# A four-batch transformer tower on one core: pieces weighed in pairs, table-given homes, a new merge table

**Profiler page.** How to read it: one execution, slowest core, us unless ns; L and a number is a source line. 1 busy time by engine, 2 the same in 40 slices (tenths; PEclk the granted TensorE clock), 3 DMA queues, 4 the chain that set the end, 5 groups by cost and what they waited for, 6 DMA issues and landing times.

```text
span 604.5 us, 8748 instructions
## 1 busy us (share of the span) xinstructions
PE 542.0 (90%) x3356; PEld 223.2 (37%) x3356; DVE 367.9 (61%) x682; ACT 272.6 (45%) x343; POOL 195.8 (32%) x130
## 2 busy tenths in 40 slices
PE   0588989999979899999999999999999999799787
PEld 0212333434553433344334422335433324345332
DVE  3335658977656968666778854452776747482431
ACT  0245434337736432686334453676453335425133
POOL 6688220020220521104113960003827005608310
PEclk9999899989967999989999999899999999899879
DMA  1941132200210540003100220000003000000002
GB/s 23 197 94 18 17 63 47 35 1 2 50 33 2 126 95 3 1 1 109 35 1 2 74 70 1 0 1 4 0 20 122 1 1 2 1 2 0 18 1 53
DMA packets 16289, 20.03 MB, mean 33 GB/s; under 512 B 8972, under 2 KB 10028, under 8 KB 16112
## 3 DMA queue, kind: packets, MB, share of 16 engines
q1 hardware_dynamic: 15224, 18.42, 13.1%
q0 software_dynamic: 1024, 1.05, 0.9%
HBM read 13.48 MB, written 1.26 MB: 24 GB/s over the span
## 4 chain that ended last, share of the span: by engine, by line
PE 67%; DVE 12%; POOL 6%; ACT 4%; issue 4%; SPq 4%; DMA 2%; POOLq 0%; DVEq 0%; ACTq 0%
PE sums_ps L890 16%; PE slot L861 11%; PE slot L1044 7%; PE sums_ps L913 6%; PE slot L972 5%; PE slot L994 4%; POOL hs L440 4%; SPq L369 3%; PE slot L1079 3%; PE slot L868 2%; PE slot L1094 2%; PE slot L876 2%; PE slot L936 2%; DVE mx L693 2%; PE slot L1095 2%
## 5 line engine op out<-in xcount | busy, mean ns | idle before, releaser
L693 DVE TENSOR_REDUCE mx<-slot 128x2 f32<-128x1024 f32 (+3 forms) x80 | 87.2, 1116 | 31.4 <-PE slot L899 15.9
L433 POOL TENSOR_TENSOR rstd<-veps,minus_half 128x8 f32<-128x8 f32 (+1 forms) x20 | 41.0, 2049 | 193.4 <-DVE veps L665 84.9
L861 PE MATMUL slot<-tp,w_s 64*128 64x512 f32 (+1 forms) x320 | 90.8, 650 | 1.7 <-DVE ql L772 1.2
L543 ACT ACTIVATE work<-slot 128x1024 f32<-128x1024 f32 (+1 forms) x80 | 72.3, 938 | 35.0 <-PE slot L899 22.7
L758 DVE TENSOR_TENSOR work<-work,slot 128x1024 f32<-128x1024 f32 x48 | 58.6, 1221 | 47.4 <-ACT work L561 43.5
L561 ACT ACTIVATE work<-slot 128x1024 f32<-128x1024 f32 x48 | 49.0, 1024 | 81.6 <-PE slot L861 81.5
L890 PE MATMUL sums_ps<-work,w 128*64 128x512 f32 x256 | 70.8, 643 | 0.0
L463 POOL TENSOR_TENSOR gx<-gx,tp 128x512 f32<-128x512 f32 x32 | 41.5, 1322 | 85.4 <-DMA gx<-gate_rows 55.3
L474 POOL TENSOR_TENSOR sums<-sums,work 128x1024 f32<-128x1024 f32 x24 | 58.3, 2427 | 5.5 <-ACT work L582 4.0
L1044 PE MATMUL slot<-gx,w_s 64*128 64x512 f32 (+1 forms) x256 | 51.1, 609 | 4.8 <-DVE ka L778 1.8
L972 PE MATMUL slot<-ks,qs 48*128 48x512 f32 (+3 forms) x192 | 42.8, 468 | 7.5 <-DMA ks<-rope_a 5.3
(11 more groups left out here) (140 smaller groups left out, 707.3 us busy)
## 6 DMA issues: line engine op xcount, KB each, us to landing
gx<-gate_rows SPq DMA_DIRECT2D x64, 128.0 KB, 3.0
w_s<-in_wcat SPq DMA_DIRECT2D x2, 1042.0 KB, 10.5
qs<-rope_b SPq DMA_DIRECT2D x32, 64.0 KB, 2.4
ks<-rope_b SPq DMA_DIRECT2D x16, 64.0 KB, 2.4
qs<-rope_a SPq DMA_DIRECT2D x16, 64.0 KB, 2.4
out<-hs SPq DMA_DIRECT2D x8, 128.0 KB, 2.2
hs<-in_table,idx POOLq DMA_INDIRECT x32, 2.5
ks<-rope_a SPq DMA_DIRECT2D x8, 64.0 KB, 2.3
```

The lines of the kernel that those rows point to most:

```text
L543: act.activation(dst[:, :, 0:n], slot[:, :, 0:n], ACT.Exp, scale=0.25).then_inc(emptied_by(b, name), 1)
L693: dve.tensor_reduce(mx[:, b % 2, :, heads[0]:heads[0] + n, blk, c], slot[:, :, 0:n * w].rearrange("p g (s w) -> p g s w", s=n), AX.X, ALU. ...
L861: ins = pe.matmul(slot[0:w.shape[1], c, :], w, src[D * c:D * c + D, :], start=True, stop=stop, skip_group_check=True, tile_position=(D * c ...
```

**Starting point.**

| what | value |
|---|---|
| median time (3 runs, 602.03 to 606.67) | 606.42 us |
| profiled execution: own time / span of the profile | 606.45 / 604.5 us |
| PE busy | 542.0 us (90%) |
| DVE / ACT / POOL busy | 367.9 (61%) / 272.6 (45%) / 195.8 us (32%) |
| PE's share of the chain that ended last | 67% (DVE 12%, POOL 6%, ACT 4%) |
| PE busy in 0 to 25 us / 25 to 560 us / 560 to 604 us | 2.5 / 505.1 / 34.4 us |
| mean granted PE clock, 25 to 100 / 100 to 200 / 200 to 500 us | 0.95 / 0.90 / 0.98 |

**Reference program.**

```python
h = take(W.T, x) masked where x == 0
n = layernorm(h); h += softmax(n @ n.T / 8) @ n                      # s1
y = layernorm(h); x2 = y + causal_attention(rmsnorm(y)) @ wo.T       # m2 (maxima), p2
f = rmsnorm(x2);  moe = sum_e gate_e * ((silu(f @ w1[e].T) * (f @ w3[e].T)) @ w2[e].T)
h += x2 + moe                                                        # moe
n = layernorm(h); h += softmax(q(n) @ k(n).T / 8) @ v(n)             # m3 (maxima), s3
n = layernorm(h); h += relu(relu(n @ W1[i] + b1[i]) @ W2[i] + b2[i]) # f5, i = argmax of the router
```

**Patch.** The weighing leaves the steps that fill. Each two pieces of `s1`, `moe`, `s3` and `f5` get a step of their own (`s1w.j`, `moew.j`, `s3w.j`, `f5w.j`) that waits for both pieces and weighs them one after the other; it stands, in the chain, two pieces (`moe`, `f5`) or three (`s1`, `s3`) behind the pair's first. The slot of each task comes from a table (`SLOTS`). The buffers of pieces become eight, and which one a piece gets comes from the plan: the free one that was given back first. `ORDER` is a new string. Small buffers shrink (`stats`, `mxt`), with waits for their reuse, and VectorE waits, before it writes `att`, for the step that last read it. The matmuls, the activations and the elementwise operations on data are the same.

```diff
-LAG = 2
+def with_weighing(stem, n, lag):
+    out, pairs = [], ["%sw.%d" % (stem, j) for j in range(n // 2)]
+    for k in range(n):
+        out.append("%s.%d" % (stem, k))
+        if k >= lag and (k - lag) % 2 == 0:
+            out.append(pairs.pop(0))
+    return out + pairs
-_moe = parts("moe", NM + LAG)
+_moe = with_weighing("moe", NM, 2)
+_moe_gx = _moe.index("moe.3") + 1
-CHAIN = (["gather", "norm1", "x1", "x1T"] + parts("s1", T + LAG)
+CHAIN = (["gather", "norm1", "x1", "x1T"] + with_weighing("s1", T, 3)
...
-         + _gx[:6] + _moe[:4] + _gx[6:] + _moe[4:]
-         + ["mo", "moT", "x4", "x4T", "q3", "k3", "v3"] + parts("m3", T) + ["negm3", "place3"] + parts("s3", T + LAG)
-         + ["c3", "c3T", "x5", "x5T", "lg5", "othT"] + parts("f5", M1 + LAG) + ["out", "outT"])
+         + _gx[:6] + _moe[:_moe_gx] + _gx[6:] + _moe[_moe_gx:]
+         + ["mo", "moT", "x4", "x4T", "q3", "k3", "v3"] + parts("m3", T) + ["negm3", "place3"] + with_weighing("s3", T, 3)
+         + ["c3", "c3T", "x5", "x5T", "lg5", "othT"] + with_weighing("f5", M1, 2) + ["out", "outT"])
...
-    "3333233323")
+    "332333321233323332323222133210133333333332323")
...
+SLOTS = (
+    "01201201201202021021021021021021021212012012012012012021021021012012012010210210210210202021021021021020120102102102"
...
+TASK, _had = {}, [0] * NSLOT
 for _b, _step in PLAN:
     for _i in range(TASKS.get(_step, 0)):
-        TASK[_b, _step, _i] = len(TASK)
+        _slot = int(SLOTS[len(TASK)])
+        TASK[_b, _step, _i] = (len(TASK), _slot, _had[_slot])
+        _had[_slot] += 1
-NWORK = 6
+NWORK = 8
+PIECE_SPANS = [("%s.%d" % (_stem, _k), "%s.%d" % (_stem, _k), "%sw.%d" % (_stem, _k // 2))
+               for _stem, _n in (("s1", T), ("moe", NM), ("s3", T), ("f5", M1)) for _k in range(_n)]
...
+PIECE = places(NWORK, PIECE_SPANS)
...
+            def wait_att_read(b, name):
+                before = [p for p in PLAN[:POS[b, name]] if p[1] in ("x1", "x4", "x5")]
+                if before:
+                    dve.wait_ge(signal[before[-1][1] + "_ready"], before[-1][0] + 1)
...
             def empty(b, step, i=0):
-                n = TASK[b, step, i]
-                if n >= NSLOT:
-                    pe.wait_ge(emptied[n % NSLOT], n // NSLOT)
-                return slots[n % NSLOT]
+                _, slot, had = TASK[b, step, i]
+                if had:
+                    pe.wait_ge(emptied[slot], had)
+                return slots[slot]
...
                 if stem == "moe":
-                    if k >= LAG:
-                        if k == LAG:
-                            claim(b, "moe")
-                        wait_emptied(pe, b, "moe.%d" % (k - LAG), 1)
-                        weigh(b, "moe", NM - 1, "moe.%d" % (k - LAG), w2[:, k - LAG, :])
...
+                if stem == "moew":
+                    if k == 0:
+                        claim(b, "moe")
+                    wait_emptied(pe, b, "moe.%d" % (2 * k), 1)
+                    wait_emptied(pe, b, "moe.%d" % (2 * k + 1), 1)
+                    for n in (2 * k, 2 * k + 1):
+                        weigh(b, "moe", NM - 1, "moe.%d" % n, w2[:, n, :])
...
```

More of the change, by code:

```diff
@@ L84 @@
 _OT0 = WEIGHED_IN[FIRST_HALF[-1]] + 1
-CHAIN = (["gather", "norm1", "x1", "x1T"] + parts("s1", T + LAG)
+CHAIN = (["gather", "norm1", "x1", "x1T"] + with_weighing("s1", T, 3)
          + ["c1", "c1T", "x2", "x2T", "qk", "rope", "qkl", "v"] + parts("m2", N2) + ["mx", "negm", "place"]
          + _p2[:_OT0] + ["ot0"] + _p2[_OT0:] + ["p2w", "ot1", "otT", "yT", "wo", "x3", "x3T", "router", "top2", "gates", "gwT"]
-         + _gx[:6] + _moe[:4] + _gx[6:] + _moe[4:]
-         + ["mo", "moT", "x4", "x4T", "q3", "k3", "v3"] + parts("m3", T) + ["negm3", "place3"] + parts("s3", T + LAG)
-         + ["c3", "c3T", "x5", "x5T", "lg5", "othT"] + parts("f5", M1 + LAG) + ["out", "outT"])
+         + _gx[:6] + _moe[:_moe_gx] + _gx[6:] + _moe[_moe_gx:]
+         + ["mo", "moT", "x4", "x4T", "q3", "k3", "v3"] + parts("m3", T) + ["negm3", "place3"] + with_weighing("s3", T, 3)
+         + ["c3", "c3T", "x5", "x5T", "lg5", "othT"] + with_weighing("f5", M1, 2) + ["out", "outT"])
 ORDER = (
[L94 to L98, removed]
-    "3333233323")
+    "01002120030000001000002010201212121310200111210121113310232003012030100131032000133003001000200201011023111310"
+    "10120000011010000212110012101213313100131000000112021031011111221102021202011111121020000320023122120010201302"
+    "10030102202010022233310023301320021320132222232321232232232111112323223233230121111330201333211112011211012110"
+    "11001120301331230030033030333303200333332312233202220233003203232220030301103223200301123213321122231121232112"
+    "12331313301122321110111011203111233032230220233223233223233233102232321223322222121323330233033303133123111303"
+    "332333321233323332323222133210133333332323")
 def in_order():
@@ L113 @@
 NSLOT = 3
+SLOTS = (
+    "01201201201202021021021021021021212012012012012012021021021012012010210210210210202021021021021020120102102102"
+    "12121021021020120120120120120120120212012012021020121021021201201201021012012010210210210120101012012012012012"
+    "01201201201021012012012012012101202102102102102101202102102012102102102102102102020120120120121021021021021020"
+    "12012012012012012012012102102101020210210210210210210210210210210210210212012120120201201021021021021021010120"
+    "120120120120201201201201")
 TASKS = {"x1T": 1, "c1T": 1, "x2T": 1, "qk": 1, "rope": 1, "v": 1, "negm": 1, "otT": 1, "yT": 1, "wo": 1, "x3T": 1,
@@ L119 @@
     TASKS.update({step: _each for step in parts(_stem, _n)})
-TASK = {}
+TASK, _had = {}, [0] * NSLOT
 for _b, _step in PLAN:
     for _i in range(TASKS.get(_step, 0)):
-        TASK[_b, _step, _i] = len(TASK)
-NWORK = 6
[L127 to L132, removed]
+        _slot = int(SLOTS[len(TASK)])
+        TASK[_b, _step, _i] = (len(TASK), _slot, _had[_slot])
+        _had[_slot] += 1
 def places(n, spans):
@@ L145, in places @@
     return home
-SUM_SPANS = [("s1", "s1.%d" % LAG, "c1"), ("p2.0", "p2.%d" % TOGETHER[1][-1], "ot0"),
-             ("p2.1", "p2.%d" % WEIGHED_IN[FIRST_HALF[-1] + 1], "ot1"), ("moe", "moe.%d" % LAG, "mo"),
-             ("s3", "s3.%d" % LAG, "c3"), ("f5", "f5.0", "out")]
+NWORK = 8
+PIECE_SPANS = [("%s.%d" % (_stem, _k), "%s.%d" % (_stem, _k), "%sw.%d" % (_stem, _k // 2))
+               for _stem, _n in (("s1", T), ("moe", NM), ("s3", T), ("f5", M1)) for _k in range(_n)]
+PIECE_SPANS += [("p2.%d" % _u, "p2.%d" % _u, "p2w" if WEIGHED_IN[_u] is None else "p2.%d" % WEIGHED_IN[_u])
+                for _u in range(N2)]
+PIECE = places(NWORK, PIECE_SPANS)
+SUM_SPANS = [("s1", "s1w.0", "c1"), ("p2.0", "p2.%d" % TOGETHER[1][-1], "ot0"),
+             ("p2.1", "p2.%d" % WEIGHED_IN[FIRST_HALF[-1] + 1], "ot1"), ("moe", "moew.0", "mo"),
+             ("s3", "s3w.0", "c3"), ("f5", "f5w.0", "out")]
 SUM = places(2, SUM_SPANS)
@@ L156 @@
             ("xp3", "x3T", "moe.%d" % (NM - 1)), ("mo", "mo", "moT"), ("xp4", "x4T", "v3"), ("c3", "c3", "c3T"),
-            ("xp5", "x5T", "f5.%d" % (M1 - 1)), ("chosen", "othT", "f5.0"), ("out", "out", "outT")]
+            ("xp5", "x5T", "f5.%d" % (M1 - 1)), ("chosen", "othT", "outT"), ("out", "out", "outT")]
 TP_END = {name: end for name, _, end in TP_SPANS}
@@ L206, in tower @@
         hs = sb("hs", [P, B, T, D])
-        stats = sb("stats", [P, B, T, 6])
+        stats = sb("stats", [P, T, 6])
         mv = sb("mv", [P, B, T, 2])
@@ L226, in tower @@
         mx = sb("mx", [P, 2, NKV, 2, T, C])
-        mxt = sb("mxt", [P, B, NH * T])
+        mxt = sb("mxt", [P, 2, NH * T])
         negm = sb("negm", [NH * T, B, P], F32R)
@@ L282, in full @@
         def full(eng, b, step, i=0):
-            n = TASK[b, step, i]
+            n, slot, _ = TASK[b, step, i]
             eng.wait_ge(signal["filled"], n + 1)
-            return slots[n % NSLOT]
+            return slots[slot]
         def done_filling(eng, b, step, i=0):
-            eng.wait_ge(signal["filled"], TASK[b, step, i] + 1)
+            eng.wait_ge(signal["filled"], TASK[b, step, i][0] + 1)
         def emptied_by(b, step, i=0):
-            return emptied[TASK[b, step, i] % NSLOT]
+            return emptied[TASK[b, step, i][1]]
         def wait_emptied(eng, b, step, i=0):
-            n = TASK[b, step, i]
-            eng.wait_ge(emptied[n % NSLOT], n // NSLOT + 1)
+            _, slot, had = TASK[b, step, i]
+            eng.wait_ge(emptied[slot], had + 1)
         def weighed_by(b, step):
-            return weighed[PIECE[b, step] % NWORK]
+            return weighed[PIECE[b, step][0]]
         def wait_weighed(eng, b, step):
-            n = PIECE[b, step]
-            eng.wait_ge(weighed[n % NWORK], n // NWORK + 1)
+            home, had, _ = PIECE[b, step]
+            eng.wait_ge(weighed[home], had + 1)
         def piece(b, step):
-            return work[:, PIECE[b, step] % NWORK, :]
+            return work[:, PIECE[b, step][0], :]
         def bank(b, stage):
@@ L466, in step @@
```

(120 more changed lines are left out.)

**Forecast.** TensorE was taken to bound the kernel, busy 542.0 of 604.5 us. Pairs gain 9 to 16 us gross, less 3 us, about 12 us: 594 us predicted, 583 to 606 eight times in ten.

**Outcome.** Change in run time: -4.3%.

The changed kernel takes 580.15 us (median; 577.62 to 581.96) against 605.41 us before: a ratio of 0.957 [0.954, 0.960].

What follows compares the result with a forecast made beforehand.

Steps and rivals of the forecast that it cites:

- TensorE bounds the kernel where the change acts, and what stands between matmuls of different shapes is lost: From 25 to 560 us TensorE idles only 30; time there is the matmuls' own plus losses between different shapes.
- A pair saves 0.15 us on its second weighing and up to 0.1 us on the fills behind, 9 to 16 us in all: On TensorE, 64 pairs replace 128 single weighings: 9.6 us from second weighings, up to 6 us from fills behind.
- The new merge order was put at nothing in the sum: TensorE's new instruction order: no gain of its own counted; fills' saving only where it really keeps fills together.
- 3 us for bursts: Slots filled in bursts may make TensorE wait for ScalarE or VectorE; 3 us taken off the gross gain.
- the objection that the prediction named as its way to a slower time: TensorE starves in bursts and at the end: 64 pairs waiting 0.3 us more, about 616 us; slower: chance 0.10.
- The granted clock was left as it was: TensorE's clock across the kernel: the prediction has no term for it and gives no size.
- Buffers and the slot table soften the waits: Eight buffers and the slot table soften TensorE's waits for ScalarE or VectorE in bursts; no separate size given.

**Why the prediction was wrong.**

**The main cause.** The change leaves TensorE the same matmuls in 26.2 us less busy time (542.0 to 515.8 us), with idle time nearly as it was (62.5 and 64.1 us). Two things go with this. TensorE changes between matmul shapes (the part of its array that a matmul takes) 314 times in place of 427, and its busy time is 17.7 us less once the clock's part is taken out; and it runs 32.7 us of its busy time at half clock in place of 49.8, worth 8.5 us by the estimate that half of such time is lost. The pairs of weighings give about 10 us of the gain, as the forecast had it; the other 15 or so come with the new merge order, to which the forecast gave nothing.

**TensorE bounds the kernel where the change acts, and what stands between matmuls of different shapes is lost: right.** With most pairs taken apart, and the new order kept, TensorE changed shape 76 times more and the kernel took 590.72 us, about 10 more than with them. With the pairs put into the old order, there were 85 changes fewer than before and TensorE's busy time fell by 12.6 us. With the clock's part taken out, the price of one change comes out as 0.16 us from before to after, 0.17 with the pairs taken apart, 0.14 with the pairs in the old order and 0.12 between the kernel before and the new order without most pairs. The Trainium skill says in its page "TensorEngine Tiling (Array Packing)", section Tiling Modes, that a change of the tiling mode drains the engine. These traces agree that a change costs time, 0.12 to 0.17 us; they do not show a drain as such.

**A pair saves 0.15 us on its second weighing and up to 0.1 us on the fills behind, 9 to 16 us in all: right for the pairs.** A pair holds TensorE for 1.87 us, where two single weighings took 2.02. Taking most pairs apart under the new order cost 10.3 us of busy time. The forecast counted 64 pairs in place of 128 single weighings; along the traces it was 115 groups before and 55 after, nearly the same saving.

**The new merge order was put at nothing in the sum (pairs 9 to 16 us, less 3 us for bursts): this is the step that failed.** The prediction priced the pairs and passed over the order. The order is the larger part: with most pieces weighed singly, the new order, with its slot table and eight buffers, took 590.72 us against 606.47, 15.7 us less. In the profiled executions 11.5 us of that go with the clock and 4.4 with fewer changes of shape. The order also seems to decide whether the pairs pay. In the old order, with eight buffers and the slots taken in turn, they gave nothing (608.57 us against 606.47, ratio 1.002 [0.999, 1.005]), since the 12.6 us saved in busy time came back as 16.7 us of idle time, spread over waits for VectorE, ScalarE, GpSimd and a DMA. This is near the objection that the prediction named as its way to a slower time. With the new order the idle time grew by 1.6 us only, so the 3 us for bursts were enough there.

**The granted clock was left as it was: the missing term.** The profile before showed a mean of 0.90 from 100 to 200 us, and the prediction did not ask what that costs or what the change would do to it. Of the 15.2 us between the profiled executions of the kernel before and of the new order without most pairs, 11.5 go with the clock (49.8 and 26.8 us of busy time at half clock). The clock's means over the runs are 0.958 for the kernel before (13 runs) and 0.974 for the new order without most pairs (4 runs), so this is no accident of one profile. That a wait can bring it down was tried on the kernel before alone, at one place: three needless matmul calls put into one wait of 3.24 us brought the clock of the next 18 us from 0.53 to 1.00, and the kernel took 600.45 us against 606.2. The Trainium skill's page "TensorE: Matmul & The Clock Gate", Part 1, says that the lower clock is the default and activity releases it; the filled wait agrees (0.53 and 1.00). Not every fall follows a wait, though, as the last section shows.

**Buffers and the slot table soften the waits: small for the table, open for the buffers.** With the slots taken in turn in place of the table the changed kernel took 584.66 us, some 4 us more; in the profiled executions the idle time grew by 1.9 us. The buffers were not tried by themselves: the pairs in the old order had eight and gained nothing, and whether six would do with the new order is not known.

**What stays open.** Which of the new order's many moves keeps the clock up was not separated, and neither was why the pairs lose their gain in the old order; the filled wait shows that one wait can be enough to lose the clock. Waits of about this length are left in the changed kernel too: one of 3.6 us for rope rows ends at 168.0 us, and the granted clock from 170 to 188 us is 0.75. Filling that one was not tried.

**What to carry to other kernels.**

Count how often the stream of matmuls changes its tile shape, and price a change from the trace (here 0.12 to 0.17 us): that count can be cut without removing any work. A saving on the bounding engine is worth something only if the others keep up, so a new grouping and a new order have to be judged together. Where a row of the profile shows a granted clock below full, look at what the engine did just before it: if it waited, filling or moving that wait can be worth more than the wait itself.

**What the runs showed of the hardware that was not expected.**

In the kernel before, the granted clock fell during a wait of 3.24 us and stayed at half for 17 us (170.5 to 187.5 us), though TensorE was busy 15.6 of them. That wait thus cost far more than itself: with 2.84 us of matmuls in it the kernel got about 6 us faster, although it did more work. What a wait costs in this way varies: behind one of 3.94 us, which ended at 562.5 us in the same kernel, the clock was at half for 3.4 us only.

The clock also fell where TensorE had not waited. In the kernel before it was at half from 388.9 to 392.3 us, right behind sixteen matmuls of one output column each, with no wait in the rows:

```profile
386.54 1.84 PE L1110 MATMUL slot<-ones,sums 128*128 128x1 f32 x16
388.31 1.41 PE L890 MATMUL sums_ps<-work,w 128*64 128x512 f32 x4
```

The changed kernel shows the like from 411.1 us, shortly behind the same sixteen matmuls, with TensorE busy all of 402 to 411 us. Whether these matmuls bring it about was not tried.

The same program can land on different clocks. With the slots in a ring, one run took 591.77 us at a mean granted clock of 0.957 and another 584.29 us at 0.972.
